# First attention of a four-layer network: rotary parts turned once per head from doubled columns and split at eviction; router logits with the router weights stationary

### What does this kernel compute?

```python
q = hidden_states @ Wq.T                     # 16 x 128 plain columns, then 16 x 64 rotary columns
k = hidden_states @ Wk.T
v = (hidden_states @ Wv.T).reshape(B, S, H, DV)
q_rope = _apply_rope(q_rope, cos, sin)       # [x1 c - x2 s, x1 s + x2 c]
k_rope = _apply_rope(k_rope, cos, sin)
scores = einsum(q_nope, k_nope) / sqrt(128) + einsum(q_rope, k_rope) / sqrt(64)
attn = softmax(scores, axis=-1)
out = einsum('bhqk,bkhd->bqhd', attn, v).reshape(B, S, H * DV) @ Wo.T
```

```python
weights = softmax(flat @ Wr, axis=-1)        # layers 1 and 2; sigmoid(X @ gate_w.T) in layer 3
top_w, top_idx = top_k(weights, K)
```

### What was edited?

In the first attention GpSimd writes the sum and the difference of each row tile twice, so that every head has 128 columns of `R` (its 64 rotary values, and the same again), and all eight tiles of `R` are kept. `QK` and the two operations that filled it are gone. TensorE turns 32 blocks of `R` in eight rounds, in the order `order`, in turn with the eight plain projections. At eviction ScalarE writes the high parts to all 128 rows of `QSH` and `KS`; VectorE writes the low part of q into rows 0 to 63 of `QSL` (rows 64 to 127 are zeroed once) and the low part of k over rows 64 to 127 of `KS`. The scores still take five products. The wait ahead of the first scores is now for the first head's four turns, with `unit_ready` for the banks. In the routers the router weights are stationary against 512 columns of x, in two halves; ScalarE copies each half to `LF`, and eight transposes turn it back to rows.

```diff
+def rope_pool_twice(nc, out, ta, tb, heads, half, s_rope):
+    o = out.rearrange("p (h c a d) -> p h c a d", c=2, a=2, d=half)
+    a, b = (x.rearrange("p (h a d) -> p h a d", a=2, d=half) for x in (ta, tb))
+    for n, op in enumerate((ALU.subtract, ALU.add)):
+        x, y = (v[:, :, n, :].unsqueeze(2).broadcast_to([P, heads, 2, half]) for v in (a, b))
+        nc.gpsimd.tensor_tensor(o[:, :, :, n, :], x, y, op).then_inc(s_rope, 1)
...
+    projections = [(2, 0), (2, 1), (0, 0), (0, 1), (3, 0), (3, 1), (1, 0), (1, 1)]
+    turns = [(m, h, hf) for h in range(2) for hf in range(2) for m in (1, 0)]
+    order = [("F", 0), ("F", 1), ("QT", 0), ("QT", 1), ("F", 2), ("QT", 2), ("QT", 3), ("F", 3), ("QT", 4), ("F", 4),
+             ("QT", 5), ("F", 5), ("QT", 6), ("F", 6), ("QT", 7), ("F", 7)]
...
             def rope(i, t):
                 pool.wait_ge(s.mul, 3 * (i * NT + t + 1))
-                if t >= 4:
-                    pool.wait_ge(s.rlk, i * NT + t - 3)
-                    pool.wait_ge(s.rlo, i * NT + t - 3)
-                rope_pool(nc, R[:, t % 4, :], TA[:, t % 2, :], TB[:, t % 2, :], rot, half, s.rope)
+                rope_pool_twice(nc, R[:, t, :], TA[:, t % 2, :], TB[:, t % 2, :], rot, half, s.rope)
...
# ScalarE
-                def high(t):
-                    act.wait_ge(s.rope, CREDIT + 2 * (i * NT + t + 1))
-                    nc.scalar.activation(QK[:, t, :, 0:2, :].bitcast(F32R),
-                                         R[:, t % 4, :].rearrange("p (h d) -> p h d", d=64)
-                                         .unsqueeze(2).broadcast_to([P, rot, 2, 64]), ACT.Copy).then_inc(s.rhi, 1)
...
+                    else:
+                        m, h, hf = turns[n]
+                        act.wait_ge(s.qt, i * NR + n + 1)
+                        nc.scalar.activation((QSH, KS)[m][:, h, hf * HALF:(hf + 1) * HALF], c.PS[:, 4 + n % 4, :], ACT.Copy,
+                                             scale=q.rot_scale if m == 0 else 1.0).then_inc(s.qth, 1)
...
# VectorE
-                def low(t):
-                    dve.wait_ge(s.rhi, i * NT + t + 1)
-                    nc.vector.tensor_tensor(QK[:, t, 0:heads, 2, :], ...
-                    nc.vector.tensor_tensor(QK[:, t, heads:rot, 2:4, :], ...
...
+                        m, h, hf = turns[n]
+                        dve.wait_ge(s.qth, i * NR + n + 1)
+                        o = (slice(64 * m, 64 * m + 64), h, slice(hf * HALF, (hf + 1) * HALF))
+                        if m == 0:
+                            nc.vector.scalar_tensor_tensor(out=QSL[o], in0=c.PS[0:64, 4 + n % 4, :], scalar=q.rot_scale,
+                                                           in1=QSH[o].bitcast(F32), op0=ALU.mult,
+                                                           op1=ALU.subtract).then_inc(s.qtl, 1)
+                        else:
+                            nc.vector.tensor_tensor(KS[o], c.PS[64:P, 4 + n % 4, :], KS[o].bitcast(F32),
+                                                    ALU.subtract).then_inc(s.qtl, 1)
...
# TensorE
+                    else:
+                        m, h, hf = turns[n]
+                        pe.wait_ge(s.rope, CREDIT + 2 * (i * NT + 4 * (hf + 1)))
+                        if n >= 4:
+                            pe.wait_ge(s.qtl, i * NR + n - 3)
+                        if n == 0:
+                            pe.wait_ge(s.lo, CREDIT + i * p.M)
+                        if n == 2:
+                            pe.wait_ge(s.acc, CREDIT + 2 * i * p.W)
+                        for j in range(4):
+                            k0 = (m * 2 + h) * P
+                            src = R[:, 4 * hf + j, k0:k0 + P]
+                            mm = nc.tensor.transpose(c.PS[:, 4 + n % 4, j * P:(j + 1) * P], src, c.ident[:, :])
+                        mm.then_inc(s.qt, 1)
...
                 def head_ready(h):
-                    pe.wait_ge(s.rte, (i + 1) * (NR // 2))
-                    pe.wait_ge(s.rtd, (i + 1) * (NR // 2))
-                    if q.plain:
-                        pe.wait_ge(s.fml, (i + 1) * NF)
+                    pe.wait_ge(s.qtl, i * NR + 4 * (h + 1))
+
+                def unit_ready(n):
+                    if n < 2:
+                        pe.wait_ge(s.fml, i * NF + 6 + 2 * n)
...
+                    return [(QTH[:, h, tq], KTH[:, h, k0:k1]), (QTH[:, h, tq], KTL[:, h, k0:k1]),
+                            (QTL[:, h, tq], KTH[:, h, k0:k1]), (QSH[:, h, tq], KS[:, h, k0:k1]),
+                            (QSL[:, h, tq], KS[:, h, k0:k1])]
...
# routers: ScalarE, then TensorE
+                for h in range(2):
+                    act.wait_ge(s.lf, h + 1)
+                    nc.scalar.activation(LF[:, h * HALF:(h + 1) * HALF], c.PS[0:E, 5 + h, :], ACT.Copy).then_inc(s.lfd, 1)
...
                 pe.wait_ge(s.lsub, 1)
+                for h in range(2):
+                    mm3(nc, c.PS[0:E, 5 + h, :], RWH, RWL, c.XTH, c.XTL,
+                        [((slice(None), k, slice(None)), (slice(None), k, slice(h * HALF, (h + 1) * HALF)))
+                         for k in range(KT)]).then_inc(s.lf, 1)
                 for t in range(NT):
-                    mm = mm3(nc, c.PS[:, 7, t * E:(t + 1) * E], c.XTH, c.XTL, RWH, RWL,
-                             [(x, (slice(None), k, slice(None))) for k, x in enumerate(xt_tile(t))])
+                    if t % 4 == 0:
+                        pe.wait_ge(s.lfd, t // 4 + 1)
+                    mm = nc.tensor.transpose(c.PS[:, 7, t * E:(t + 1) * E], LF[:, t * P:(t + 1) * P], c.ident[0:E, 0:E])
                 mm.then_inc(s.lg, 1)
```

More of the change, by code:

```diff
@@ L249, in unit_scores, with core_tensor @@
         if p.keys[u] > BANK else c.PS[:, p.bank[u], 0:p.keys[u]]
-def core_tensor(pe, nc, c, s, p, i, score_mms, pv_mms, wo_mms, head_ready, wo_ready, following=None):
+def core_tensor(pe, nc, c, s, p, i, score_mms, pv_mms, wo_mms, head_ready, wo_ready, unit_ready, following=None):
     ready = set()
@@ L264, in core_tensor @@
             pe.wait_ge(s.exp, CREDIT + i * p.U + p.before[n] + 1)
+            unit_ready(n)
             for j in range(-(-p.keys[n] // BANK)):
@@ L434, in core_take @@
 def core_take(c, A, p):
+    c.probs_at = A.at
     c.probs = A.take("probs", [P, RING, T])
@@ L472, in rope_pool, with wide_attention @@
     return nc.gpsimd.tensor_tensor(o[:, :, 1, :], a[:, :, 1, :], b[:, :, 1, :], ALU.add).then_inc(s_rope, 1)
-ROT_SEMS = "raw rawo wh wl woh wol tm mul vh tmd rope rhi rlo rlk fm fmh fml rt rte rtd"
-def rot_attention(nc, c, A, name, q):
+def rope_pool_twice(nc, out, ta, tb, heads, half, s_rope):
[4 more added lines that the diff above has]
+        nc.gpsimd.tensor_tensor(o[:, :, :, n, :], x, y, op).then_inc(s_rope, 1)
+WIDE_SEMS = "raw rawo wh wl woh wol tm mul vh tmd rope fm fmh fml qt qth qtl zero"
+def wide_attention(nc, c, A, name, q):
     mark = A.at
-    s = c.sems.take(name, LN_SEMS + " " + CORE_SEMS + " " + ROT_SEMS)
+    s = c.sems.take(name, LN_SEMS + " " + CORE_SEMS + " " + WIDE_SEMS)
     rot, half = q.rot, 32
@@ L489, in rot_attention @@
     cat = rcols + q.vcols
-    plain = 2 * KT * D if q.plain else 0
+    plain = 2 * KT * D
     wcols = plain + KT * cat
     heads = q.heads
-    kh = rot - heads
-    p = core_plan(heads, q.cols, q.causal, q.plain, 2 if q.plain else 4, 2 if q.plain else 3)
+    p = core_plan(heads, 1, False, True, 2, 2)
     raw = A.take("raw", [P, wcols])
@@ L500, in rot_attention @@
     core_take(c, A, p)
-    QS = A.take("QS", [P, heads, T], F32R)
-    KRH, KRL = A.take("KRH", [P, kh, T], F32R), A.take("KRL", [P, kh, T], F32R)
-    if q.plain:
[L504 to L510, removed]
-    TA, TB = A.take("TA", [P, 2, rcols]), A.take("TB", [P, 2, rcols])
[L512 to L523, removed]
+    QSH = A.take("QSH", [P, heads, T], F32R)
+    QSL = nc.alloc_sbuf_tensor_at("QSL", [P, heads, T], F32R, offset=c.xn_at)
+    KS = A.take("KS", [P, heads, T], F32R)
+    QTH, QTL = A.take("QTH", [P, heads, T], F32R), A.take("QTL", [P, heads, T], F32R)
+    KTH, KTL = A.take("KTH", [P, heads, T], F32R), A.take("KTL", [P, heads, T], F32R)
+    VH, VL = A.take("VH", [P, NT, q.vcols], F32R), A.take("VL", [P, NT, q.vcols], F32R)
+    TA, TB = A.take("TA", [P, 2, rcols]), A.take("TB", [P, 2, rcols])
+    PTH, PTL = A.take("PTH", [P, 2, NT, HALF // 2], F32R), A.take("PTL", [P, 2, NT, HALF // 2], F32R)
+    p.pt = lambda u, j, nb: PTH[:, (u[1] // 2) % 2, 4 * j:4 * j + nb, (u[1] % 2) * P:(u[1] % 2 + 1) * P]
+    p.ptl = lambda u, j, nb: PTL[:, (u[1] // 2) % 2, 4 * j:4 * j + nb, (u[1] % 2) * P:(u[1] % 2 + 1) * P]
+    assert A.at <= SBUF_END, A.at
+    R = A.take("R", [P, NT, 2 * rcols])
+    assert A.at <= SBUF_END, A.at
     def cat_w(w):
@@ L533, in rot_attention @@
     wpart = [slice(0, wcols // 2), slice(wcols // 2, wcols)]
-    NF = 4 * heads if q.plain else 0
-    turned = [("q", h) for h in range(heads)] + [("h", h) for h in range(kh)] + [("l", h) for h in range(kh)]
-    NR = 2 * len(turned)
```

(135 more changed lines are left out.)

7 lines of the change are left out of this document (removed).

### What does the profiler show before the change?

One profiled execution on the slowest core, in us unless ns is written; L12 is line 12 of the kernel. 1 busy time (PEld: TensorE's weight loads), 2 busy tenths in 40 slices (PEclk: granted clock), 3 DMA queues, 4 the chain that ended last, 5 costly groups with the idle time before them and its releaser, 6 DMA issues. The chain is left out here.

```text
span 2651.7 us, 46516 instructions
## 1 busy us (share of the span) xinstructions
PE 2432.4 (92%) x16640; PEld 1965.2 (74%) x16640; DVE 1702.0 (64%) x3366; ACT 1295.3 (49%) x2660; POOL 472.7 (18%) x622
## 2 busy tenths in 40 slices
PE   6999999999999987999999999799997888899799
PEld 5978888797888876666666665688886677666587
DVE  6666665666656667666666665566765547677567
ACT  3544545445454434565555665243435223477543
POOL 2011010111101013212221210122222202321021
PEclk9999999999999988999999999799998869899899
DMA  2000000000000011110000000111101010001011
GB/s 63 17 5 16 4 20 16 4 16 4 16 4 0 1 50 43 27 27 19 19 21 23 21 17 1 31 47 47 47 30 24 10 47 14 20 21 38 21 39 44
DMA packets 37874, 61.98 MB, mean 23 GB/s; under 512 B 9280, under 2 KB 19600, under 8 KB 36560
## 3 DMA queue, kind: packets, MB, share of 16 engines
q1 hardware_dynamic: 37728, 60.03, 7.9%
HBM read 45.99 MB, written 1.05 MB: 18 GB/s over the span
## 5 line engine op out<-in xcount | busy, mean ns | idle before, releaser
L376 DVE TENSOR_REDUCE negmax<-PS 128x1 f32<-128x1024 f32 x128 | 156.7, 1225 | 205.8 <-PE PS L272 205.8
L163 PE MATMUL PS<-XTH,WH 128*128 128x512 f32 x624 | 253.4, 406 | 20.1 <-DVE QTL L690 11.5
L356 ACT ACTIVATE PTH<-PS 128x512 fp32r<-128x512 f32 x256 | 139.1, 596 | 248.4 <-PE PS L289 248.4
L163 PE MATMUL PS<-XTL,WH 128*128 128x512 f32 x624 | 250.4, 401 | 0.0
L163 PE MATMUL PS<-XTH,WL 128*128 128x512 f32 x624 | 250.0, 401 | 0.0
L1991 DVE COPY PT<-PS 128x512 f32<-128x512 f32 (+3 forms) x176 | 93.9, 534 | 217.6 <-PE PS L2071 216.6
L1054 DVE SCALAR_TENSOR_TENSOR X<-PS,G,X 128x256 f32<-128x256 f32 x448 | 185.2, 476 | 2.9 <-PE PS L163 2.9
L952 ACT ACTIVATE HH<-HF 128x512 fp32r<-128x512 f32 x124 | 78.4, 632 | 197.2 <-DVE HF L1038 183.2
L388 DVE TENSOR_TENSOR PTL<-PS,PTH 128x512 fp32r<-128x512 f32 x256 | 163.8, 682 | 11.9 <-ACT PTH L356 11.9
L348 ACT ACTIVATE probs<-PS,negmax 128x1024 f32<-128x1024 f32 x128 | 143.2, 1119 | 46.0 <-DVE negmax L376 46.0
L2071 PE MATMUL PS<-ident,probs 128*128 128x128 f32 x1152 | 158.7, 274 | 1.8 <-ACT PT L1883 1.7
(11 more groups left out here) (319 smaller groups left out, 7079.6 us busy)
## 6 DMA issues: line engine op xcount, KB each, us to landing
raw<-f_wgu SPq DMA_DIRECT2D x54, 256.0 KB, 2.6
raw<-a_w SPq DMA_DIRECT2D x8, 1024.0 KB, 4.8
rawd<-f_wd SPq DMA_DIRECT2D x54, 128.0 KB, 2.5
rawo<-a_wo SPq DMA_DIRECT2D x16, 256.0 KB, 2.6
CH<-QH SPq DMA_DIRECT2D x32, 128.0 KB, 2.3
CL<-QL SPq DMA_DIRECT2D x32, 128.0 KB, 2.3
raw<-a_w SPq DMA_DIRECT2D x8, 384.0 KB, 3.0
WE<-f_w SPq DMA_DIRECT2D x1, 3072.0 KB, 13.0
```

The costliest lines, as they stand in the source:

```text
L163: mm = nc.tensor.matmul(out, a[la], b[rb], start=start and n == 0, stop=stop and n == len(parts) - 1)
L356: nc.scalar.activation(p.pt(p.units[n], j, nb), c.PS[:, T_BANK + m % 2, 0:nb * P] .rearrange("p (b q) -> p b q", q=P), ACT.Copy).then_inc( ...
L376: nc.vector.tensor_reduce(c.negmax[:, n % RING:n % RING + 1], unit_scores(c, p, n), AX.X, ALU.max, negate=True).then_inc(s.max, 1)
```

### What were the times without the change?

| | before |
|---|---|
| median of three runs | 2655.2 us |
| the profiled execution | 2653.64 us, span 2651.7 us |
| granted TensorE clock, mean | 0.962 |
| PE (matmul) busy | 2432.4 us, 92% |
| PEld (weight load) busy | 1965.2 us, 74% |
| DVE (VectorE) busy | 1702.0 us, 64% |
| ACT (ScalarE) busy | 1295.3 us, 49% |
| POOL (GpSimd) busy | 472.7 us, 18% |

### What was predicted before the run?

The prediction took TensorE to set the first attention's time. It summed 46 us there and 8 us in three routers to 54 us, gave back 3 us, and forecast 2604 us, between 2588 and 2626 us.

### Faster or slower?

Run time went down by 2.4%.

The changed kernel takes 2590.59 us, median of four runs (2587.62 to 2592.96), against 2655.0 us (2652.38 to 2657.67) for the kernel before, also of four runs. The ratio is 0.9757, with a 95% interval of 0.974 to 0.9774.

What follows compares the result with a forecast made beforehand.

Steps and rivals of the forecast that it cites:

- TensorE sets the time of that stretch: First attention, from a pair's projections to its scores: TensorE is the limit, and 5.7 us a pair go.
- The 16 transposes saved in each pair: Turns of the rotary parts on TensorE: 16 of 48 transposes go, at 0.116 us each, 1.9 us a pair.
- The load of the low parts on VectorE makes the wait of 1.42 us in the projections: Plain projections, second pair: the 1.42 us wait goes as low parts, 0.7 us a tile, leave VectorE.
- The other two waits, 1.37 and 1.06 us, go because the turns stand between projections: Among and after the turns: both waits for evictions go once the other 32 transposes stand between projections.
- The sum of the attention, 46 us: First attention: 1.9 us of transposes and 3.85 us of waits, 5.7 us a pair, 46 us for eight.
- the 3 us given back: Taken off the 54 us sum for a wait here and there at the new order's edges.
- GpSimd's doubled operations are in time: First attention: two operations of 0.73 us a tile, 1.46 us, so tile 7 is there for the third round.
- A router saves 2.5 to 3 us, 8 us for three: Three routers, each holding TensorE 9.55 us before: 2.5 to 3 us less in each, 8 us in all.
- The twelve matmuls: New router: twelve matmuls of 512 columns at the low clock, twice 0.235 us each, at most 5.6 us.
- The copy and the turning back: New router, after its matmuls: the copy and the turning back add about 1.5 us.
- What a router saves arrives in full, as the sum has it: Three routers: all 8 us saved are on the way to the expert projections and count in full.

### Why was the prediction right in direction and range, and where it fell short?

Main cause of the outcome: of the 65.2 us by which the profiled span is shorter, 49.6 us are the first attention, where TensorE's stretch from a pair's first projection to its first score went from 33.06 us (29.11 us busy) to 26.50 us (all busy) in the second pair, and became 5.0 to 7.2 us shorter in each of the eight. With the attention's change alone, the routers as before, the kernel took 2601.9 us against 2652.9 us, 51 us less. The routers give the rest, 11 to 14 us. The forecast of 2604 us was 13 us too high, and its range, 2588 to 2626 us, held with 2.6 us to spare: all the sizes that were off were too small.

**TensorE sets the time of that stretch: right.** Two more transposes in each round of turns, 128 in all, cost 14.5 us (2605.1 us in place of 2590.6 us), 0.113 us each, the pace of 0.116 us that they had in the kernel before. The 16 transposes saved in each pair, forecast at 1.9 us, are worth 1.8 us by that.

**The load of the low parts on VectorE makes the wait of 1.42 us in the projections: the load costs time, but that it alone made this wait is not shown.** The forecast took 0.7 us a tile off VectorE; there were two operations, and they took 0.82 us of its time together. Putting 0.82 us of VectorE work back on each row tile cost 17 us, 2.1 us a pair, and the stretch grew from 26.50 to 29.04 us. But in the projections only 0.23 and 0.17 us of waiting came back; 1.36 us were a new wait of the third round of turns for GpSimd, which waits for VectorE. In the kernel before, the low parts of the last two tiles, 1.64 us, also stood ahead of the eviction that TensorE waited for, and no run put them back there.

**The other two waits, 1.37 and 1.06 us, go because the turns stand between projections: wrong in the main.** With the turns put after all projections and nothing else changed, the kernel took 2605.5 us. That gives back 15 us, 1.6 us a pair, where these waits are 2.4 us. With the turns last, 48 transposes again and the load on VectorE back, the kernel took 2618.6 us, and the scores came 5.26 us after the first turn, without a wait in between, where it was 8.05 us before the change. What had kept them back was two other things that changed along with the move. ScalarE's evictions of the turns stood behind its table load of 1.28 us and its copy of the output weights of 0.63 us; moving them there again, on top of those edits, cost 12.7 us and brought the wait back, 1.31 us in place of 1.37 us. And the first score waited for all turns of both heads, where it now waits for the first head's; putting that back as well cost another 26.5 us (21.7 us by the profiled spans). This last is more than its share in the change: the wait came to 2.12 us in place of 1.06 us, as VectorE writes all low parts here, and in five of eight pairs TensorE's clock fell behind it, 7 us in all. That both matter is shown with the turns last; with the turns between the projections neither was put back. The prediction counted these waits at the right size, but gave them to the wrong edit. On the table load, the Trainium skill (ScalarE: Activation LUTs, What ACT_TABLE_LOAD costs) states about 1283 ns for the load, whatever the set; the trace agrees, with 1.28 us.

**The sum of the attention, 46 us: short by 5 us, and the 3 us given back were not lost.** The parts forecast for a pair, 3.85 us of waits and 1.86 us of transposes, are 5.7 us; 6.56 us were measured. The wait rows alone miss what a stop costs. A stop in the projections keeps TensorE from its pace of one matmul in 0.23 us for longer than the row says: the next matmul after it starts 0.34 us later, and the last one before it ran out its 0.39 us. By the starts of the matmuls, the stop of 1.42 us cost 1.69 us, the two of 1.37 and 1.06 us cost 1.46 and 1.15 us, and a fourth one in the projections, 0.10 us of idle time and in no row of the forecast, cost 0.37 us: 4.67 us in place of 3.85. With 1.8 us of transposes that is the 6.56 us, within 0.1 us. The new order made no new wait: VectorE and ScalarE keep up with a projection and a round of turns.

**GpSimd's doubled operations are in time: right.** They took 0.737 us each, against the 0.73 us taken from the nearest shape, and TensorE waited for none of them: in the second pair the last one ended at 147.07 us, and the round that reads it began at 148.71 us. The slack is thin: with 0.82 us more of VectorE work a tile, that round waited 1.36 us for GpSimd.

**A router saves 2.5 to 3 us, 8 us for three: mis-sized.** The last router holds TensorE 5.39 us in place of 9.55 us, and the one in layer 1 holds it 5.86 us in place of 10.23 us, 4.2 to 4.4 us each. The twelve matmuls were all put at half clock at 0.47 us, 5.6 us; at the low clock they start 0.43 us apart, and in the last router the first five ran at some 0.23 us, so that they took 4.3 us. The copy and the turning back, put at 1.5 us, took 1.1 us. And the projections behind the router were left out of the sum: in layers 1 and 3 the first nine to eleven matmuls there ran at 0.43 us, low clock, and now they run at 0.23 us, some 2 us less. In layer 2 the projections wait for a low part of the weights on GpSimd behind the router, 4.01 us now and 3.71 us before, and begin at the low clock in both. So the larger part of a router's gain is less work, 48 matmuls at 0.213 us, 10.2 us, against twelve at 0.43 us and 1.1 us, 6.2 us; TensorE's clock adds some 2 us in layers 1 and 3. The Trainium skill (TensorE: Matmul & The Clock Gate, What's actually happening) says that "the default state is throttled, and activity releases the throttle". The trace agrees in the new router of layer 1, where the clock was 0.50 at first and 1.00 in the projections. It differs in the old one, which kept PE busy for 10.20 of 10.20 us by the profile while the granted clock was 0.50 throughout.

**What a router saves arrives in full, as the sum has it: not in layer 1.** Its router and the matmuls behind it save 6 us, but from the first transposes of its feed-forward part to those of the next attention the kernel is only 2.95 us faster (320.38 us before, 317.43 us after). TensorE now comes earlier to the first down projection, which waits for VectorE, busy with the choice of experts until then:

```profile
1706.04 0.35 PE L163 MATMUL PS<-DH,HH 128*128 128x256 f32 x1 [0.55 <-DVE HL L1041]
```

```profile
1652.04 0.35 PE L163 MATMUL PS<-DH,HH 128*128 128x256 f32 x1 [2.37 <-DVE HL L1026]
```

```profile
1652.30:1656.00 3.70, 3.70 (x17) 3.37 (x17) 1.87 (x5) 0.63 (x1) 0.00 (x0) 0.54 0.00 0
```

The wait (first the kernel before, then the changed one, with the window behind its wait) grew by 1.8 us, and behind it the granted clock was 0.54 where it was 1.00 before, which cost another 1.5 us. The feed-forward parts of layers 2 and 3 are 5.6 us shorter each.

Not settled: layer 1's stretch took 317.4 us in the changed kernel and 314.8 us in the one with the old waits put back, with the same router, so these stages vary by 3 us between kernels that are the same there; why is open.

### What carries over to other kernels?

A wait in a profile names who released it, not which edit will remove it. Before giving a wait to a reordering, list all that stands ahead of the releaser in its own queue (here a table load and a copy of weights that nothing needed yet) and what else the wait asks for (here a head that is used much later). Put back one on top of the other, these two cost 12.7 and 26.5 us, where undoing the reordering alone cost 15 us. Costs that were put back one by one gave 46 us and together 28 us, so the effects of single edits don't add up to the gain: put them back together and see what is missing. Look also at what a kernel with waits put back does behind them, as the clock can fall there and make them look dearer than they were. And when few output columns are wanted, try holding the narrow operand stationary and streaming the wide one, even if the result must be turned back: here 48 matmuls became twelve and eight short transposes, and TensorE was held 4.2 to 4.7 us less.

### What did the runs show of the hardware that was not expected?

TensorE's granted clock fell while it worked without a pause. In the kernel with the old routers and nine plain matmuls of 512 columns ahead of that of layer 1, the clock was 1.00 when the 48 matmuls of 32 columns began, 0.83 in the window of 2 us from 1643 us, and 0.50 from 1645 us on, with PE and PEld shown busy 2.00 of 2.00 and 3.00 of 3.00 us. Their pace went from 0.11 to 0.213 us. Twelve plain matmuls of 512 columns ahead of layer 3's router, with its 48 matmuls of 8 columns, had the same end: 0.99 in the window from 2465 us, 0.50 in the one from 2467 us. With the router weights stationary and 512 columns streamed, the clock of layer 1's router was 0.50 for 3.8 us, 0.91 in the next 2.1 us and 1.00 in the projections. So the busy share of the profile alone does not tell whether the clock is high.

It also fell behind waits in the first attention. With all the old waits put back, TensorE stood still for 1.31 and 2.12 us ahead of a pair's first scores, and in five of eight pairs the matmuls behind them then started 0.43 us apart for a while, the clock at 0.65 in the first 2.22 us, before it was 1.00 again. With waits of 1.37 and 1.06 us, in the kernel before, it stayed at 1.00 behind the first scores of every pair.
